# First attention: value matmuls in two column halves, a later normalisation, and one maximum over two banks

**Profile.** How to read it: one execution, slowest core, us unless ns; L and a number is a source line. 1 busy time by engine, 2 the same in 40 slices (tenths; PEclk the granted TensorE clock), 3 DMA queues, 4 the chain that set the end, 5 groups by cost and what they waited for, 6 DMA issues and landing times.

```text
span 1018.7 us, 13666 instructions
## 1 busy us (share of the span) xinstructions
PE 770.5 (76%) x4771; PEld 421.2 (41%) x4771; DVE 703.4 (69%) x2243; ACT 458.2 (45%) x889; POOL 189.7 (19%) x169
## 2 busy tenths in 40 slices
PE   0627868899999999999999864692552786878997
PEld 0223334433333334333433253692351565454443
DVE  4899346788888887888788023342679999833565
ACT  0404233377777777777777720471220232514000
POOL 7892130000000000000000005005413123504000
PEclk9867967699999999999999965696665665958999
DMA  3508600400000000000000001211000000010000
GB/s 106 213 6 33 32 1 0 166 1 1 1 1 1 1 1 1 1 2 1 1 1 1 1 1 36 75 38 45 11 2 0 2 2 1 0 42 0 11 11 21
DMA packets 16724, 22.14 MB, mean 22 GB/s; under 512 B 2561, under 2 KB 14097, under 8 KB 15761
## 3 DMA queue, kind: packets, MB, share of 16 engines
q1 hardware_dynamic: 15120, 18.13, 8.4%
q0 software_dynamic: 1536, 3.15, 1.1%
HBM read 17.67 MB, written 5.11 MB: 22 GB/s over the span
## 4 chain that ended last, share of the span: by engine, by line
PE 55%; DVE 21%; ACT 9%; POOL 8%; issue 5%; DMA 2%; ACTq 0%; SPq 0%; DVEq 0%; POOLq 0%
PE banks L1328 13%; PE banks L1315 11%; PE banks L1655 6%; ACT s_probs L567 4%; DVE s_normed L1085 2%; DVE s_normed L1091 2%; PE banks L1466 2%; ACT s_scratch L567 2%; POOL s_normed L361 2%; PE banks L1475 2%; PE banks L1260 2%; PE banks L1353 2%; PE banks L1221 2%; DVE s_w_rwkv L1094 2%; DVE s_w_rwkv L1080 2%
## 5 line engine op out<-in xcount | busy, mean ns | idle before, releaser
L824 DVE TENSOR_REDUCE s_mq<-banks 128x1 f32<-128x512 f32 x512 | 316.0, 683 | 48.0 <-PE banks L1260 47.8
L1315 PE MATMUL banks<-s_klo,s_kstack 64*128 64x512 f32 x512 | 186.2, 450 | 32.3 <-ACT s_probs L567 22.0
L567 ACT ACTIVATE s_probs<-banks 128x512 f32<-128x512 f32 x344 | 179.3, 601 | 58.5 <-PE banks L1315 58.5
L1260 PE MATMUL banks<-s_kstack,s_qmax 64*128 64x512 f32 x512 | 192.4, 464 | 6.4 <-DVE s_mq L824 5.0
L1315 PEld LDWEIGHTS banks<-s_klo,s_kstack 64*128 64x128 f32 x512 | 83.7, 187 | 188.2 <-ACT s_probs L567 101.3
L567 ACT ACTIVATE s_scratch<-banks 128x512 f32<-128x512 f32 x168 | 87.2, 602 | 27.7 <-PE banks L1315 27.7
L1179 PE MATMUL banks<-s_ident,s_scratch 128*128 128x128 f32 x160 | 33.8, 369 | 85.2 <-DVE s_scratch L726 36.9
L1260 PEld LDWEIGHTS banks<-s_kstack,s_qmax 64*128 64x128 f32 x512 | 84.7, 190 | 20.2 <-DVE s_mq L824 14.7
L1328 PE MATMUL banks<-s_probs,s_vals 128*32 128x512 f32 x688 | 92.5, 610 | 0.0
L1179 PEld LDWEIGHTS banks<-s_ident,s_scratch 128*128 128x128 f32 x160 | 24.7, 187 | 94.1 <-POOL s_scratch L429 34.4
L389 POOL TENSOR_TENSOR s_scratch<-s_scratch,s_normed 128x512 f32<-128x512 f32 x3 | 3.9, 1285 | 313.2 <-ACT s_scratch L554 313.2
(11 more groups left out here) (284 smaller groups left out, 1386.7 us busy)
## 6 DMA issues: line engine op xcount, KB each, us to landing
s_scratch<-in_moe_w SPq DMA_DIRECT2D x2, 2048.0 KB, 9.8
s_vals<-in_gp SPq DMA_DIRECT2D x2, 1024.0 KB, 7.9
slots_in<-in_zrow SPq DMA_DIRECT2D x1, 1472.0 KB, 46.6
slots_out<-s_scratch SPq DMA_DIRECT2D x11, 128.0 KB, 1.8
s_scratch<-in_pe SPq DMA_DIRECT2D x1, 1024.0 KB, 5.3
s_probs<-in_sel SPq DMA_DIRECT2D x1, 1024.0 KB, 4.8
s_vals<-in_w_ex SPq DMA_DIRECT2D x1, 1024.0 KB, 4.8
out_h<-s_resid SPq DMA_DIRECT2D x4, 256.0 KB, 2.3
```

The costliest lines, as they stand in the source:

```text
L567: act.activation(prob(m)[:, h, :], ring(score_slot(u, k, h)), ACT.Exp, scale=HD ** -0.5).then_inc(s["ring_out"], 1)
L824: dve.tensor_reduce(mq[:, 2 * t + h, kq:kq + 1], mbank(m), AX.X, ALU.max).then_inc(s["mxr_done"], 1)
L1260: pe.matmul(mbank(m), QM[u % 2][head_rows(h), t * P:(t + 1) * P], KST[head_rows(h), u % PAIRS, kq * CT:(kq + 1) * CT], start=True, stop=Tr ...
L1315: pe.matmul(ring(r), KST[head_rows(h), u % PAIRS, k * P:(k + 1) * P], QE[u % 2][head_rows(h), :], start=True, stop=True, tile_position=(64 ...
```

**Timings so far.**

| What | Value |
|---|---|
| median of 3 runs | 1020.71 us (1019.86 to 1021.15) |
| profiled execution | 1020.56 us, span 1018.7 us |
| busy TensorE, VectorE, ScalarE | 770.5, 703.4, 458.2 us |
| scores L1315, maxima's scores L1260 | 512 each, 450 and 464 ns |
| value matmuls L1328 | 1024 instructions |
| exponentials L567 | 512, 601 and 602 ns; four back to back take 2.06 us |
| maxima L824 | 512, 683 ns |

**Computes.**

```python
q = (x @ Wq + bq).reshape(b, s, H, HD)      # H = 8, HD = 16
k = (x @ Wk + bk).reshape(b, s, H, HD)
v = (x @ Wv + bv).reshape(b, s, H, HD)
scores = jnp.einsum('bqhd,bkhd->bhqk', q, k) / jnp.sqrt(jnp.float32(HD))
attn = jax.nn.softmax(scores, axis=-1)      # needs the row maximum and the row sum
o = jnp.einsum('bhqk,bkhd->bqhd', attn, v).reshape(b, s, d) @ Wo + bo
h = _layernorm(x + o, ln1_g, ln1_b)
```

**Patch.** The value matmuls of two key tiles are no longer issued together every second step: columns 0 to 255 are done in one step and 256 to 511 in the next. One VectorE reduction over two neighbouring banks takes the maxima of both heads of a key tile, for all units but the first; TensorE's matmul for either head waits until the pair of banks is free. The bank of the value matmuls, the ring and the four banks of the maxima change numbers. The sum of the last unit comes one step later and after the value matmuls, its copy one step later, the attended transposes and the projection at steps 10 and 12 instead of 5 and 7, and VectorE normalises after five more tiles of maxima.

```diff
@@ -204,22 +203,22 @@
             return 2 + sum(unit_slots(v) for v in range(u))
 
         def dsum_slot(u):
-            return first_slot(u + 1) + (6 if u + 1 < UNITS else 0)
+            return first_slot(u + 1) + (8 if u + 1 < UNITS else 0)
 
         def score_slot(u, k, h):
 
             late = u >= PAIRS and u % PAIRS == 0
-            extra = (u >= 1 and k > 2) + (late and k > 5) + (late and k > 7) + (u + 2 < UNITS and k > 9) \
+            extra = (u >= 1 and k > 3) + (u + 2 < UNITS and k > 9) + (late and k > 10) + (late and k > 12) \
                 + (u + 1 < UNITS and k > 13)
             return first_slot(u) + 2 * k + h + extra
 
         def attended_slot(q):
             u = PAIRS * (q + 1)
-            return score_slot(u, 5, 1) + 1 if u < UNITS else first_slot(UNITS) + 1
+            return score_slot(u, 10, 1) + 1 if u < UNITS else first_slot(UNITS) + 1
 
         def projected_slot(q):
             u = PAIRS * (q + 1)
-            return score_slot(u, 7, 1) + 1 if u < UNITS else first_slot(UNITS) + 2
+            return score_slot(u, 12, 1) + 1 if u < UNITS else first_slot(UNITS) + 2
 
         def qmax_slot(u):
             return 1 if u == 1 else score_slot(u - 2, 9, 1) + 1
...
@@ -229,11 +228,11 @@
 
         def ring(r):
 
-            return B[3 + r % 3]
+            return B[4 + r % 3]
 
         def mbank(m):
 
-            return B[m % 3] if m < 2 * TILES else B[MAXBANKS[m % 4]]
+            return B[m % 3] if m < 2 * TILES else B[m % 4]
 
         DS = S[6][:, CT:CT + 2 * TPC * (HD + 1)]
 
...
@@ -536,7 +535,7 @@
                 act.wait_ge(s["av_done"], 8 * (u + 1))
                 if u >= 1:
                     act.wait_ge(s["dsum_done"], u)
-                act.activation(S[5][:, 0:CT], B[6], ACT.Copy).then_inc(s["xev_ready"], 1)
+                act.activation(S[5][:, 0:CT], B[7], ACT.Copy).then_inc(s["xev_ready"], 1)
 
             def attended(q):
 
...
@@ -566,17 +565,17 @@
                         act.wait_ge(s["st_done"], 2 * m + h + 1)
                         act.activation(prob(m)[:, h, :], ring(score_slot(u, k, h)), ACT.Exp,
                                        scale=HD ** -0.5).then_inc(s["ring_out"], 1)
-                    if k == 1 and u >= 1:
+                    if k == 2 and u >= 1:
                         weighed(u - 1)
-                    if k == 2 and u >= 1:
+                    if k == 3 and u >= 1:
                         summed(u - 1)
-                    if k == 5 and u >= 1 and u % PAIRS == 0:
-                        attended(u // PAIRS - 1)
-                    if k == 7 and u >= 1 and u % PAIRS == 0:
-                        projected(u // PAIRS - 1)
                     if k == 9 and u + 2 < UNITS:
                         act.wait_ge(s["qsel_done"], u + 3)
                         filled(QM[u % 2], qmax_slot(u + 2))
+                    if k == 10 and u >= 1 and u % PAIRS == 0:
+                        attended(u // PAIRS - 1)
+                    if k == 12 and u >= 1 and u % PAIRS == 0:
+                        projected(u // PAIRS - 1)
                     if k == 13 and u + 1 < UNITS:
                         act.wait_ge(s["qe_done"], u + 2)
                         filled(QE[(u + 1) % 2], qexp_slot(u + 1))
...
@@ -817,10 +816,16 @@
                 normed(2, c, X, H, RA[2], s["xh3_ready"])
             def maxes(u, a, b):
                 for i in range(a, b):
+                    kq, t = divmod(i, TPC)
+                    if u >= 1:
+                        m = u * 32 + 2 * i
+                        dve.wait_ge(s["mxp_done"], m + 2)
+                        dve.tensor_reduce(mq[:, 2 * t:2 * t + 2, kq], PS[:, m % 4:m % 4 + 2, :], AX.X,
+                                          ALU.max).then_inc(s["mxr_done"], 2)
+                        continue
                     for h in range(2):
                         m = u * 32 + 2 * i + h
                         dve.wait_ge(s["mxp_done"], m + 1)
-                        kq, t = divmod(i, TPC)
                         dve.tensor_reduce(mq[:, 2 * t + h, kq:kq + 1], mbank(m), AX.X,
                                           ALU.max).then_inc(s["mxr_done"], 1)
 
...
@@ -884,10 +889,10 @@
                 more = u + 1 < UNITS
                 if more:
                     maxes(u + 1, AHEAD, AHEAD + 3)
+                if more:
+                    maxes(u + 1, AHEAD + 3, AHEAD + 8)
                 if u >= 1:
                     normalize(u - 1)
-                if more:
-                    maxes(u + 1, AHEAD + 3, AHEAD + 8)
                 if u >= PAIRS and u % PAIRS == 1:
                     stats3(u // PAIRS - 1)
                 if u >= PAIRS and u % PAIRS == 2:
...
@@ -1254,7 +1259,7 @@
                 u, i, h = m // 32, m % 32 // 2, m % 2
                 kq, t = divmod(i, TPC)
                 if m >= 2 * TILES:
-                    pe.wait_ge(s["mxr_done"], max(m - 3, 2 * TILES))
+                    pe.wait_ge(s["mxr_done"], max(m - h - 2, 2 * TILES))
                 elif m >= 3:
                     pe.wait_ge(s["mxr_done"], m - 2)
                 pe.matmul(mbank(m), QM[u % 2][head_rows(h), t * P:(t + 1) * P],
...
@@ -1315,9 +1320,10 @@
                 pe.matmul(ring(r), KST[head_rows(h), u % PAIRS, k * P:(k + 1) * P], QE[u % 2][head_rows(h), :],
                           start=True, stop=True, tile_position=(64 * h, 0)).then_inc(s["st_done"], 1)
 
-            def weigh(u, kp):
+            def weigh(u, kp, half):
 
                 j = u % PAIRS
+                cols = slice(half * CT // 2, (half + 1) * CT // 2)
                 pe.wait_ge(s["ring_out"], score_slot(u, 2 * kp + 1, 1) + 1)
                 if kp == 0 and u >= 1:
                     pe.wait_ge(s["xev_ready"], u)
...
@@ -1325,9 +1331,10 @@
                     for par in range(2):
                         k = 2 * kp + par
                         q = 32 * (2 * h + par)
-                        ins = pe.matmul(B[6][q:q + 32, :], valh(k, 2 * j + h), prob(u * TILES + k)[:, h, :],
-                                        start=kp == 0, stop=kp == TILES // 2 - 1, tile_position=(0, q))
-                ins.then_inc(s["av_done"], 1)
+                        ins = pe.matmul(B[7][q:q + 32, cols], valh(k, 2 * j + h), prob(u * TILES + k)[:, h, cols],
+                                        start=kp == 0 and half == 0, stop=kp == TILES // 2 - 1 and half == 1, tile_position=(0, q))
+                if half == 1:
+                    ins.then_inc(s["av_done"], 1)
 
             def attended(q):
                 pe.wait_ge(s["on_ready"], PAIRS * (q + 1))
...
@@ -1382,21 +1389,20 @@
                             if m % 32 == 0:
                                 pe.wait_ge(s["ring_out"], qmax_slot(u + 2) + 1)
                             max_scores(m)
-                    if k == 2 and u >= 1:
-                        dsum(u - 1)
-                    if k == 5 and u >= 1 and u % PAIRS == 0:
-                        attended(q - 1)
-                    if k == 7 and u >= 1 and u % PAIRS == 0:
-                        project(q - 1)
                     if k == 9 and u + 2 < UNITS:
                         ring_free(qmax_slot(u + 2))
                         qsel(u + 2, ring(qmax_slot(u + 2)), True).then_inc(s["qsel_done"], 1)
+                    if k == 10 and u >= 1 and u % PAIRS == 0:
+                        attended(q - 1)
+                    if k == 12 and u >= 1 and u % PAIRS == 0:
+                        project(q - 1)
                     if k == 13 and u + 1 < UNITS:
                         with_max(u + 1)
-                    if k % 2 == 1:
-                        v, kp = divmod(u * (TILES // 2) + (k - LAG) // 2, TILES // 2)
-                        if v >= 0:
-                            weigh(v, kp)
+                    v, kp = divmod(u * (TILES // 2) + (k - LAG) // 2, TILES // 2)
+                    if v >= 0:
+                        weigh(v, kp, (k + 1) % 2)
+                    if k == 3 and u >= 1:
+                        dsum(u - 1)
                 if u + 1 < UNITS:
                     pe.wait_ge(s["ring_out"], qexp_slot(u + 1) + 1)
             def channels3(c):
...
@@ -1412,7 +1418,9 @@
             pe.wait_ge(s["mxr_done"], 2 * TILES * UNITS)
             for c in range(CHUNKS - 1):
                 channels3(c)
-            weigh(UNITS - 1, TILES // 2 - 1)
+            weigh(UNITS - 1, TILES // 2 - 2, 1)
+            for half in range(2):
+                weigh(UNITS - 1, TILES // 2 - 1, half)
             dsum(UNITS - 1)
             attended(CHUNKS - 1)
             project(CHUNKS - 1)
```

More of the change, by code:

```diff
@@ L25 @@
 LEAD = 2 * AHEAD + 1
-MAXBANKS = [0, 1, 2, 7]
 PSLOTS = 6
@@ L869, in projected @@
                 dve.wait_ge(s["xb_ready"], q + 1)
-                dve.tensor_tensor(tokv(4)[:, tl(q), :], bt4(3 + projected_slot(q) % 3), X[:, tl(q), :],
+                dve.tensor_tensor(tokv(4)[:, tl(q), :], bt4(4 + projected_slot(q) % 3), X[:, tl(q), :],
                                   ALU.add).then_inc(s["y_ready"], 1)
```

**Predicted.** It took the attention loop's round of two key tiles (2.67 us) as the bound; the maxima's cycle would make it 2.79 us, 0.06 us a tile times 16 tiles and 15 units: 14 us more, 1035 us, range 1008 to 1056.

**Effect.** Change in run time: +2.8%.

The changed kernel took 1049.72 us (1049.28 to 1051.03), the kernel before 1020.93 us beside it. The ratio is 1.0276, with a 95% interval of 1.0257 to 1.0295: slower by 28.8 us. The forecast was 14 us slower.

A forecast was written before the change was run, and what follows sets the result against it.

The forecast's parts named there:

- this cycle: Attention loop: double reduction, head 0's matmul, value matmuls, head 1's matmul, next double reduction; 2.79 us for two tiles.
- no longer starve for ScalarE: TensorE's scores in the attention loop: only half the value matmuls stand between two tiles' scores, ending ScalarE's starvation.
- the sum of the cycle: Maxima in the attention loop: 1.22 + 0.43 + 0.57 + 0.57 = 2.79 us for two tiles, 0.06 us more a tile.
- The time from a matmul to the reduction that needs it: Maxima, TensorE to VectorE: put at 0.57 us in the cycle of two tiles.
- the slope of 1.03 ns a column: VectorE's reductions: from 512 columns at 0.69 us and 32 at 0.187, giving 1.22 us for 1024 columns.
- needs 1.34 us a tile, as now: TensorE in the attention loop: 0.34 + 0.43 + 0.57 us a tile, so no gain from the halves.
- The half's slot of 0.57 us: Halved value matmuls on TensorE: estimated at 0.50 us plus the 0.07 us by which the group outlasts its slot.
- the step from the second score to the value matmuls: TensorE's change of shape in every tile, from a score to value matmuls: taken as 0.43 us.
- only shifts small work: Later normalisation and moved projections: claimed to only shift small work, counted as nothing.

**Why the prediction was right or wrong.**

**The main cause.** The changed kernel is slower because it ties VectorE and TensorE into one cycle through a pair of banks: a double reduction frees the pair (1.23 us), TensorE issues the matmul of head 0 (0.05 us later), the value matmuls stand behind it (0.42 and 0.58 us until the matmul of head 1), and 0.63 us later the pair's next double reduction can start. That is 2.91 us for two key tiles against 2.67 before, and 0.12 us x 240 tiles is 28.8 us of the 28.8 measured (1049.72 against 1020.93 us). That the two agree to the decimal is in part luck, as other differences of 2 to 4 us cancel. The proof is the order: with both heads' matmuls issued in one step, before the value matmuls, all work kept and one matmul less of lead, the kernel took 1004.3 us, 45 us less. With the single reductions put back, and the halves and the moved small work kept, it took 1000.9 us.

**Direction and mechanism: right.** The prediction named this cycle and said that the kernel would be slower. It also said that TensorE would no longer starve for ScalarE: its wait before the scores fell from 32.3 us to 0.0. When whole value matmuls were put in the same place, the round became 3.34 us and the kernel 1106 us.

**The size: half of what it was, and the step that failed is the sum of the cycle.** It was put at 2.79 us for two tiles, 14 us in all; it measured 2.91 and 28.8 us. Three terms were short or missing. The time from a matmul to the reduction that needs it was put at 0.57 us and is 0.63. The 0.57 was read rightly, but from reductions of one bank: where VectorE had waited more than 0.25 us, they start 0.56 to 0.57 us after their matmul in all 35 places of the kernel before between 215 and 560 us, and in all 32 of the kernel with single reductions and halves. Reductions of two banks start 0.63 to 0.64 us after it in 88 of 92 places of the changed kernel. So the double reduction itself brings the 0.06 us, and no row of the kernel before could show them; why it does stays open. The step from the end of a reduction to the matmul that it frees was left out and is 0.05. The double reduction was put at 1.22 us and is 1.23; the slope of 1.03 ns a column mixed the mean of 683 ns with the 0.69 us of the row, and from 0.69 and 0.187 it is 1.05 ns, which gives the 1.23. These 0.12 us look small, but the forecast was a difference of two nearly equal numbers, 2.79 and 2.67, so that an error of 4% in the cycle halved the loss. A range of 1008 to 1056 us allowed for it; the point did not.

**TensorE alone "needs 1.34 us a tile, as now": wrong.** It needs 1.23. The half's slot of 0.57 us was right, though it was only an estimate from the whole group's. But the step from the second score to the value matmuls was taken as 0.43 us, which is what it measures when the score had waited and begins late; behind a score that goes without a wait it is 0.32 to 0.33. The halves therefore had a gain, which the prediction denied: with single reductions, the halves and the moved small work, the kernel is 19 us faster than before, and the last unit of the changed kernel, which has no maxima, took 30.0 us from the mark of its maxima to its last sum instead of 33.6.

Scores on half of the rows follow each other at 0.23 us where nothing holds them, and value matmuls on all of the rows come only 0.32 to 0.43 us after one. The Trainium skill, "TensorEngine Tiling (Array Packing)", section "Key Properties", says that changing the tiling mode drains the engine. The trace agrees in so far as the step between the two shapes is longer than the 0.23 us between two scores; the drain itself is not seen in it. The first score behind value matmuls is also 0.50 us long here and those that follow 0.39.

**The later normalisation "only shifts small work": wrong in what it is for.** It did not show as a cost, so the sum did not suffer. But with it back at its old place, and the projections too, the kernel took 1090.9 us. VectorE waited 2.5 us at it with a pair of banks held, TensorE 1.4 us for the pair, and behind twelve of the 14 such waits it then ran at half clock. In three units before the first projection that run took 3.1 us a unit more than the changed kernel, so it is the normalisation.

**Beyond the cycle.** The 15 units with maxima took 32.9 us more, 4 us above the cycle's 28.8, and the last one 3.6 us less. Three units without transposes or projection took 2.01 us more each, against 1.92 by the cycle, so most of the 4 us lies in other units; the cause was not taken apart. The way to the loop was 2.9 us shorter, and what follows the last sum 2.5 us longer; why was not looked into.

**What to carry to other kernels.**

When one reader takes two buffers at once, the first one written stays idle until the second is written, and both stay held until the read ends; so issue their two writers side by side, and look at what stands between them in an engine that runs in order. Joining two reductions of 512 columns saved no measurable time here (1004.3 us with, 1000.9 us without), while the wrong order cost 45 us. Where a forecast is the difference between an old and a new cycle, add every small step (end of one to start of next, last matmul to reader) before trusting its size. A step that was read from another form of the instruction can differ in the new one, here 0.57 us against 0.63, and more rows of the old form would not have shown it.

**What the runs showed of the hardware.**

- A short stall can cost more than itself. With the normalisation at its old place TensorE stood 1.41 us behind VectorE in each of 14 units. After twelve of these stalls its granted clock went to 0.50, that is 1.2 instead of 2.4 GHz, once for all of 378 to 384 us, and then rose again; after two it stayed at 1.00. The units took 29.55 us each (184.1 to 627.4 us between the first and the last mark), against 26.97 in the changed kernel, which has stalls of 1.0 us that end at 342.3, 450.1 and 558.4 us and no fall of the clock there. The clock can also fall without such a stall. With whole value matmuls and the double reduction it fell between 389 and 390 us, where TensorE's waits of the 3 us before were 0.28 and 0.18 us, and eight value matmuls took 1.93 us instead of 1.06. The Trainium skill, "TensorE: Matmul & The Clock Gate", section "What's actually happening", describes a gate with just these two levels, set by how busy the engine has been; the trace agrees on the two levels.
- A reduction of one bank starts 0.56 to 0.57 us after the start of the matmul of 0.50 us that it waited for, and one of two banks 0.63 to 0.64 us after it. From the end of the matmul that is 0.07 against 0.14 us, and the 0.14 also holds behind the matmuls of 0.39 us in the kernel with both heads in one step.
- Two neighbouring banks in one reduction take 1224 ns against 2 x 683 ns for two, but queued reductions overlap at their ends. Seven of one bank took 4.27 us in the kernel before, which is 0.60 us from start to start, and two of two banks 2.36 us where the value matmuls were whole, which is 1.14. So the joint one would save about 0.06 us a pair where VectorE is the limit (an estimate from these starts).
